# Two transformer layers, one core: three quarters of the patch embedding moved into the first attention, a sixth weight unit loaded early, a re-banked tail, another layout of the slot outputs, and constants loaded one stage sooner

**Profiler page.** The page is one execution under the profiler, slowest core; times in us unless marked ns, Lnnn a source line. Parts: engine busy times, 40 slices in busy tenths (PEclk is TensorE's granted clock), DMA queues, the critical chain, the costliest instruction groups (busy, mean ns, idle before and its releaser), DMA issues. The chain is left out here.

```text
span 983.1 us, 24044 instructions
## 1 busy us (share of the span) xinstructions
PE 781.6 (79%) x8360; PEld 655.7 (67%) x8361; DVE 569.4 (58%) x1401; ACT 425.3 (43%) x1055; POOL 361.9 (37%) x389
## 2 busy tenths in 40 slices
PE   2489999999986656565559988952489999999993
PEld 2368888888865443343436766742479999999993
DVE  1727878778752211111466888868946565656562
ACT  4436776666741211111104776545234444444441
POOL 1323444443321000000003667624765555555552
PEclk8758999999975887788858999975589999999998
DMA  9391000000001999999329000016113332323331
GB/s 281 80 427 44 3 2 2 2 2 2 2 1 34 354 427 427 424 425 429 158 65 421 1 1 0 1 44 176 49 41 54 50 53 47 53 50 49 54 48 20
DMA packets 34037, 118.09 MB, mean 120 GB/s; under 512 B 7522, under 2 KB 24324, under 8 KB 29476
## 3 DMA queue, kind: packets, MB, share of 16 engines
q1 hardware_dynamic: 23108, 104.30, 27.6%
q0 software_dynamic: 10848, 12.67, 8.0%
HBM read 105.77 MB, written 11.14 MB: 119 GB/s over the span
## 5 line engine op out<-in xcount | busy, mean ns | idle before, releaser
L1694 POOL DMA_INDIRECT out_h<-x_ys,idx x55 | 87.5, 1591 | 97.5 <-ACT x_ys L1719 89.2
L1818 PE MATMUL psum<-w_pairs,x_h_hi 128*128 x330 | 101.8, 370 | 1.6 <-DVE x_h_lo L1746 1.1
L1820 PE MATMUL psum<-w_pairs,x_h_lo 128*128 x330 | 82.8, 251 | 0.0
L1069 PE MATMUL psum<-flat,yT 64*32 64x384 f32 x672 | 47.7, 658 | 38.1 <-issue 36.8
L1746 DVE TENSOR_TENSOR x_h_lo<-psum,x_h_hi 128x384 fp32r<-128x384 f32 x110 | 56.2, 552 | 36.9 <-ACT x_h_hi L1715 36.9
L1270 POOL MEMSET b_ones<- 96x96 f32 x1 | 0.2, 179 | 201.3 <-POOLq L138 201.3
L538 POOL TENSOR_SCALAR a_u<-flat,a_mv 96x192 f32<-96x192 f32 x32 | 24.2, 757 | 133.5 <-DVE a_mv L675 133.5
L1719 ACT ACTIVATE x_ys<-x_ys,cw 128x192 f32<-128x192 f32 x55 | 25.1, 456 | 104.2 <-DVE x_ys L1757 104.2
L1818 PEld LDWEIGHTS psum<-w_pairs,x_h_hi 128*128 128x128 f32 x330 | 61.9, 188 | 3.8 <-issue 3.8
L1715 ACT ACTIVATE x_h_hi<-psum 128x384 fp32r<-128x384 f32 x110 | 48.0, 489 | 35.4 <-PE psum L1807 32.2
L1820 PEld LDWEIGHTS psum<-w_pairs,x_h_lo 128*128 128x128 f32 x330 | 62.9, 191 | 0.1
(11 more groups left out here) (265 smaller groups left out, 2283.1 us busy)
## 6 DMA issues: line engine op xcount, KB each, us to landing
flat<-in_slot_w SPq DMA_DIRECT2D x27, 2304.0 KB, 26.3
m_ring_last<-in_slot_w SPq DMA_DIRECT2D x5, 2304.0 KB, 27.0
flat<-in_moe_w SPq DMA_DIRECT2D x1, 10752.0 KB, 29.2
flat<-in_x_patches SPq DMA_DIRECT2D x4, 1536.0 KB, 15.0
out_h<-flat SPq DMA_DIRECT2D x1, 2304.0 KB, 12.2
xtab<-flat SPq DMA_DIRECT2D x4, 576.0 KB, 4.0
m_y<-in_fc_b SPq DMA_DIRECT2D x4, 384.0 KB, 12.5
x_xg<-xtab,idx POOLq DMA_INDIRECT x55
```

The costliest lines, as they stand in the source:

```text
L1069: mm = pe.matmul(b_h[n][r][B * c:B * (c + 1), :], g.yT[rows, k, SC * gr + c, :], w1[c // 2][rows, c % 2, k, n * N2:(n + 1) * N2], start=(k ...
L1694: pool.indirect_dma_start(out=A["out"][:, :], out_offset=bass.IndirectOffsetOnAxis(ap=g.idx[:, i:i + 1], axis=0), in_=ys[:, i % 2, :], in_ ...
L1818: pe.matmul(b_y[u % 2], h_hi[:, k, :], g.w_pairs[:, :, k, bass.ds(e, 1), :].rearrange("p two a d -> p two (a d)"), start=(k == 0), stop=False)
L1820: mm = pe.matmul(b_y[u % 2][:, 1, :], h_lo[:, k, :], g.w_pairs[:, 1, k, bass.ds(e, 1), :].rearrange("p a d -> p (a d)"), start=False, stop ...
```

**Timings so far.**

| | before |
|---|---|
| median of three runs | 986.32 us (984.41 to 988.2) |
| the profiled execution: its time, its span | 984.93 us, 983.1 us |
| busy TensorE / VectorE / ScalarE / GpSimd | 79% / 58% / 43% / 37% |
| mean granted TensorE clock | 0.87 of full speed |
| DMA | 118.09 MB, mean 120 GB/s |

**Reference program.**

```python
h = concat([conv(sign(x + move), sf * sign(w), stride=16, pad=1), txt], axis=1)     # 32 x 96 x 192
h = h + attn0(layernorm(h))                          # 12 heads
# slot mixture on layernorm(h): xn = rms_norm(.) * norm_weight, tok = l2_normalize(xn)
logits = einsum('sd,btd->bst', l2_normalize(slots) * scale[:, None], tok)            # 64 slots
y = einsum('btd,bst->bsd', xn, softmax(logits, axis=-1))
y = einsum('sio,bsi->bso', fc1_weight, y) + fc1_bias          # 64 x 192 x 768, own weights per slot
y = einsum('sio,bsi->bso', fc2_weight, gelu(y)) + fc2_bias
h = h + einsum('bsd,bst->btd', y, softmax(logits, axis=-2))
h = h + attn1(layernorm(h))                          # rope, causal, one head of 192
h = h + top2_experts(layernorm(h))                   # 8 experts, 192 -> 768 -> 192
```

**Change tried.**

1. embed is gone as a block. Chunk 0 is embedded at the head of attention0; chunks 1 to 3 (tiles 4 to 15) are interleaved into its first six steps, through one PSUM bank. The layer norm is made per chunk, with Ln and Exp instead of Sqrt and reciprocal. The raw patches now lie where weight units 0 to 4 go, which are loaded when the last tile is out.
2. The attention's p, vv and kT lie in the sixth ring buffer, whose weight unit is loaded during the tail of attention0. dm and dT have one buffer instead of two.
3. For the last chunk of the slot part (END), logits, turns and gather use banks freed by the attention; its products are made as items arrive, and its combine turn is put after its gather.
4. y2 and y2T have the slots (and items) innermost, so that the transpose reads and writes contiguously; the bias add and the matmuls of combine read with a stride instead.
5. attention1's constants are loaded at the end of slot_ffn's queue into a buffer of their own (late), which route reuses.

```diff
 # attention0, sync
+            for c in range(NCH):
+                sp.dma_start(x_raw[:, c, :, :],
+                             A["x_patches"][:, :, c * CHT:(c + 1) * CHT].rearrange("k p n -> p k n")).then_inc(s_x[c], 16)
+                sp.dma_start(g.h[T_IMG:T, of_part(c), :], A["txt"][of_part(c)].rearrange("b t d -> t b d")).then_inc(s_txt[c], 16)
+                if c == 0:
+                    sp.dma_start(g.ident[:, :], A["ident"]).then_inc(g.s_const, 16)
+                    load_attention0(sp, A, g)
+            sp.wait_ge(s_out, 2 * NCH * TPC)
             for n in range(NU - 1):
                 load_unit(sp, A, g, n)
+            sp.wait_ge(s_sc, B)
+            sp.wait_ge(s_pTp, NG * B)
+            sp.wait_ge(s_oTp, B)
+            load_unit(sp, A, g, NU - 1)
 # gpsimd
+            edge(0)
+            edge(1)
...
             def norm_input(b):
+                pool.wait_ge(s_nmr, b // SPC + 1)
...
+                if t == 1:
+                    edge(2)
+                if t == 4:
+                    edge(3)
 # scalar
+            sign(0, range(KC))
...
+            sign(1, range(KC))
...
+            first_scale(0)
+            sign(2, range(KC // 2))
...
+                if t == 0:
+                    sign(2, range(KC // 2, KC))
+                if t == 1:
+                    sign(3, range(KC // 2))
+                if t == 2:
+                    sign(3, range(KC // 2, KC))
+                if t in (2, 4, 6):
+                    first_scale(t // 2)
 # tensor; embedded(t) = [4 + 2t, 5 + 2t] for t in 0..5
+            def tile(n):
+                pe.wait_ge(s_edge, n // TPC + 1)
+                if n > TPC:
+                    pe.wait_ge(s_out, 2 * n)
+                for k in range(KC):
+                    mm = pe.matmul(bank_tile(n), x_sign[:, k, n * 128:(n + 1) * 128], w_sign[:, k, :],
+                                   start=(k == 0), stop=(k == KC - 1))
+                mm.then_inc(s_tile, 1)
...
                 if t < B + LAG:
                     transposes(t)
+                for n in embedded(t)[:1]:
+                    tile(n)
...
                 of_batch(t, 4, output)
+                for n in embedded(t)[1:]:
+                    tile(n)
                 of_chunk(t, 2 * CH, products)
+                if t == B + 2:
+                    last_product(B - 4)
+                if t >= B + 2:
+                    of_batch(t, LAG, last_product)
...
-                of_chunk(t, 2 * CH + 3, turn_combine)
-                if t < LAST - 2:
+                if t < B + CH:
+                    of_chunk(t, 2 * CH + 3, turn_combine)
                     of_chunk(t, 3 * CH + 2, gather)
-            gather(NQ - 1)
+                if t == B + CH:
+                    gather(END - 1)
+            gather(END)
+            turn_combine(END)
 # the last gather's waits
                 pe.wait_ge(s_dTs, q + 1)
-                if q + 1 < NQ:
+                if q + 2 < NQ:
                     pe.wait_ge(s_dsub, q + 2)
+                elif q + 2 == NQ:
+                    pe.wait_ge(s_cTs, q + 1)
                 else:
-                    pe.wait_ge(s_cTs, q + 1)
+                    pe.wait_ge(s_lg, q + 1)
 # soft_moe, slot_ffn, combine, attention1
-        g.y2 = sb("y2", [128, SH, HALF])
-        g.y2T = g.ring[2][:, 0:B * HALF].rearrange("p (b d) -> p b d", b=B)
+        g.y2 = sb("y2", [128, HALF, SH])
+        g.y2T = g.ring[2][:, 0:B * HALF].rearrange("p (d b) -> p d b", b=B)
...
-            load_unit(sp, A, g, NU - 1)
...
                 load_unit(sp, A, g, u)
+            load_attention1(sp, A, g)
...
-            v.transpose(g.y2T.rearrange("p b d -> p d b"), g.y2[:, :, :].rearrange("p s d -> p d s")).then_inc(s_y2T, 1)
+            v.transpose(g.y2T.rearrange("p d b -> p (d b)"), g.y2[:, :, :].rearrange("p d s -> p (d s)")).then_inc(s_y2T, 1)
...
-                    mm = pe.matmul(g.ps[0:T, 2 * (b % NB) + half, 0:HALF], g.combT[rows, b, :], g.y2T[rows, b, :],
+                    mm = pe.matmul(g.ps[0:T, 2 * (b % NB) + half, 0:HALF], g.combT[rows, b, :], g.y2T[rows, :, b],
```

More of the change, by code:

```diff
@@ L11 @@
 import itertools
+import math
 import numpy as np
@@ L162, in build @@
         g.lnt = sb("lnt", [T, 4, B])
+        g.late = sb("late", [128, 6 * D + 4 * D + T + 2 * NE])
+        g.a1 = dict(zip(("wqkv", "cos", "sin", "nsin", "mask", "wr"),
+                        carve(g.late, ([HALF, 2, 3 * D], [T, 2 * D], [T, D], [T, D], [T, T], [HALF, 2, NE]))))
+        g.s_a1 = sem("s_a1")
         NF = NU - 1
@@ L213, in build, with carve @@
         held.close()
+def carve(whole, shapes):
+    at = 0
+    for rows, *rest in shapes:
+        size = math.prod(rest)
+        part = whole[0:rows, at:at + size]
+        yield part if len(rest) == 1 else part.rearrange("p (a b) -> p a b", a=rest[0]) if len(rest) == 2 else (
+            part.rearrange("p (a b c) -> p a b c", a=rest[0], b=rest[1]))
+        at += size
 def layernorm_scale(eng_v, eng_s, g, s):
@@ L285, in load_unit, with load_attention1 @@
     sp.dma_start(g.ring[u % NU], src).then_inc(g.s_ring[u % NU], 16)
+def load_attention1(sp, A, g):
+    w = g.a1
+    sp.dma_start(w["wqkv"][:, :, :], A["a1_wqkv"].rearrange("(k p) n -> p k n", k=2)).then_inc(g.s_a1, 16)
+    sp.dma_start(w["cos"][:, :], A["rope_cos"]).then_inc(g.s_a1, 16)
+    sp.dma_start(w["sin"][:, :], A["rope_sin"]).then_inc(g.s_a1, 16)
+    sp.dma_start(w["nsin"][:, :], A["rope_nsin"]).then_inc(g.s_a1, 16)
+    sp.dma_start(w["mask"][:, :], A["causal"]).then_inc(g.s_a1, 16)
+    sp.dma_start(w["wr"][:, :, :], A["moe_wr"].rearrange("(k p) e -> p k e", k=2)).then_inc(g.s_a1, 16)
 def load_attention0(sp, A, g):
@@ L300, in load_attention0 @@
     sp.dma_start(w["hmask"][:, :], A["head_mask"]).then_inc(g.s_w0, 16)
[L303 to L420, removed]
@@ L430, in attention0 @@
     LAST = B + LAG + 5
+    NTOKI = B * T_IMG
+    CHT = 512
+    NCH = NTOKI // CHT
+    TPC = CHT // 128
+    SPC = CHT // T_IMG
     with ExitStack() as ctx:
@@ L442, in attention0 @@
         qT = sb("qT", [HALF, 2, 2, T])
-        kT = sb("kT", [HALF, 2, 2, 2, T])
-        vv = sb("vv", [T, 4, NH, HPAD])
-        p = sb("p", [T, 2, NH, T])
+        n_p, n_vv, n_kT = 2 * NH * T, 4 * NH * HPAD, 8 * T
+        assert n_p + n_vv + n_kT == UNIT
+        last = g.ring[NU - 1]
+        p = last[0:T, 0:n_p].rearrange("p (i h t) -> p i h t", i=2, h=NH)
+        vv = last[0:T, n_p:n_p + n_vv].rearrange("p (i h d) -> p i h d", i=4, h=NH)
+        kT = last[0:HALF, n_p + n_vv:UNIT].rearrange("p (i m a t) -> p i m a t", i=2, m=2, a=2)
         pT = sb("pT", [T, NG, HG, T])
@@ L459, in attention0 @@
         lg = sb("lg", [T, 2, CH, NS])
-        dm = sb("dm", [NS, 2, CH, T])
-        dT = sb("dT", [T, 2, CH, NS])
+        dm = sb("dm", [NS, CH, T])
+        dT = sb("dT", [T, CH, NS])
         cs = sb("cs", [T, 2, 3, CH])
         dsm = sb("dsm", [NS, 2, 3, CH])
+        sizes = (NCH * KC * CHT, KC * NTOKI // 2, KC * D, KC * D // 2, 128, D, KC, KC)
+        assert sum(sizes) <= (NU - 1) * UNIT
+        x_raw, x_sign, w_raw, w_sign, ones, sf, move, keep = (
+            g.flat[:, at - n:at] for at, n in zip(itertools.accumulate(sizes), sizes))
+        x_raw = x_raw.rearrange("p (c k n) -> p c k n", c=NCH, k=KC)
+        x_sign = x_sign.bitcast(BF16).rearrange("p (k n) -> p k n", k=KC)
+        w_raw = w_raw.rearrange("p (k e) -> p k e", k=KC)
+        w_sign = w_sign.bitcast(BF16).rearrange("p (k e) -> p k e", k=KC)
+        s_we, s_ones, s_wsign, s_wabs, s_sfps, s_sf = (
+            sem(n) for n in ("we", "ones", "wsign", "wabs", "sfps", "sf"))
+        s_x = [sem(f"x{c}") for c in range(NCH)]
+        s_txt = [sem(f"txt{c}") for c in range(NCH)]
+        s_sign, s_row, s_edge, s_tile, s_out, s_est, s_lnv, s_lnl, s_lnr, s_nmr = (
+            sem(n) for n in ("sign", "row", "edge", "tile", "out", "est", "lnv", "lnl", "lnr", "nmr"))
         s_w, s_slw = g.s_w0, g.s_slw
@@ L485, in attention0, with bank_pT, b_raw, b_lgT @@
         scores = g.ps[0:T, 3:6, 0:HG * T].rearrange("p r (h t) -> p r h t", t=T)
[L486 to L491, removed]
+        END = NQ - 1
+        def bank_pT(b, r):
+            return g.ps[0:T, (6, 4, 5)[r] if b == B - 1 else 6, 0:HG * T]
+        def b_raw(q):
+            return g.ps[0:T, 3 if q == END else 7, 0:CH * NS].rearrange("p (b s) -> p b s", b=CH)
+        def b_lgT(q):
+            return g.ps[0:NS, 1 if q == END else 7, 0:CH * T].rearrange("p (b t) -> p b t", b=CH)
+        def b_dT(q):
+            return g.ps[0:T, 4 if q == END else 7, 0:CH * NS].rearrange("p (b s) -> p b s", b=CH)
+        def b_cT(q):
+            return g.ps[:, 5 if q == END else 7, 0:CH * T].rearrange("p (b t) -> p b t", b=CH)
+        def b_y(q):
+            return g.ps[:, 3 if q == END else 7, 0:CH * KQ * SH].rearrange("p (b k s) -> p b k s", b=CH, k=KQ)
         block = ctx.enter_context(nc.Block())
@@ L507, in of_chunk, with of_part, embedded, bank_tile @@
                 stage(q)
+        def of_part(c):
```

(171 more changed lines are left out.)

55 lines of the change are left out of this document (21 added, 34 removed).

**Estimate beforehand.** The prediction took five stages behind barriers as the bound, so savings add: head 12, tail 3, slot networks 5.5, transpose 2, constants 5, together 27.5 us, giving 959 us, range 949 to 969.

**Effect.**

| | before | after |
|---|---|---|
| median | 987.26 us (984.41 to 991.48, 4 runs) | 959.46 us (956.14 to 962.02, 4 runs) |
| the profiled execution: its time, its span | 984.93 us, 983.1 us | 959.00 us, 957.2 us |
| busy TensorE / VectorE / ScalarE / GpSimd | 79% / 58% / 43% / 37% | 81% / 60% / 44% / 38% |
| mean granted TensorE clock | 0.87 | 0.877 |

What follows compares the result with a forecast made beforehand.

Steps and rivals of the forecast that it cites:

- the head: Start of the kernel to attention's first steps: input normalised about 20 us earlier, less 8 to 10 for tiles; net 12 us.
- the attention's tail: End of the first attention: last gather no longer behind the combine copy, no wait for the previous yT copy; 3 us.
- the slot networks: slot_ffn: follows the DMA, full at 425 GB/s; one 2.36 MB weight unit fewer in the stream saves 5.5 us.
- a transpose: Transpose of the slot outputs, 3,072 elements: 5.44 us falls to about 3.5 when contiguous; 2 us.
- constants: Start of attention1: its first matmul, after 10.63 us idle on a DMA, can start about 5 us earlier.
- what the interleaved tiles add to the attention's first steps: Attention's first six steps: twelve tiles on TensorE, 95% busy at clock 0.51, 0.88 us each, give back 8 to 10 us.
- The forecast's counter-case: Embedding work on ScalarE and GpSimd delays first steps 20 us, strided operand doubles combine; about 990 us, slower by over 0.5%: 0.02.
- The strided operand: Combine, in the slower case: its matmuls double, set the pace and stretch that 19.5 us stage to twice its length.

**Why the sum was right and its terms were not.**

The forecast was 959 us, by 12 us at the head, 3 in the attention's tail, 5.5 in the slot networks, 2 for a transpose, 5 for constants. Measured: 959.46 us, ratio 0.9713 (0.9666 to 0.976). The main cause was named rightly and sized 7 us too low; the slot networks, 3.9 us short, and the stages after them, 3.8 us longer where no change was forecast, made up for it. That the sum fits this closely is luck.

**The head, 19.0 us instead of 12: the main cause.** Embedding three of four chunks inside the attention's first steps lets the attention begin after one chunk. Its first input transpose moved from 50.6 to 28.5 us, where the forecast had 20 us of advance. With the interleaving alone undone the kernel took 977.8 us, 18.4 more than the changed kernel, with the first transpose at 50.8 us again and the third item from the end reached at 274.6 us (274.3 before, 255.3 in the changed kernel): the head's gain is the overlap, and merging the blocks, arranged chunk after chunk, gave none by itself.

The step that failed is what the interleaved tiles add to the attention's first steps. The forecast priced them on TensorE at the half clock of the kernel before, at 0.88 us a tile, and let the steps grow by the 8 to 10 us that this makes. The tiles' matmuls did take 9.9 us of TensorE (four tiles at 1.12 to 1.17 us, eight at 0.66), but the steps grew by only 3.1: the sixth item's values matmuls start 58.3 us after the first input transpose, for 55.2 before, and from there on both kernels keep one pace. What the forecast had wrong is that the steps would stay at half clock. The granted clock rose to 1.0 at about 38 us, some 10 us into the attention, where the kernel before stayed at 0.50 for 28 us; and from then on the pace was set, by the busy shares, by VectorE, 33.7 us busy of the 36 from 40 to 76 us (TensorE 30.2), which scales the tiles and takes their statistics. The forecast's counter-case, ScalarE and GpSimd holding the steps up by 20 us, did not come.

So part of the head's gain goes with a better clock, and how large a part stays open. The kernel before has 22.6 us of matmul time at half clock between 52 and 76 us; by estimate from that, at most 11 us would have gone there at full clock. What lifts the clock was not found. Filling TensorE's idle time ahead of the attention in the kernel before gave 985.4 us (before: 985.8), with the clock at 0.98 ahead of the first steps and at 0.50 again within them. Holding its weight loads back gave 985.2 (before: 986.4), still at 0.50 to 78 us. Adding 13 MB of loads to the changed kernel's first steps gave 958.9, still at 1.0 from 38 us. By the Trainium skill, page "TensorE: Matmul & The Clock Gate", Part 1, section "What's actually happening", half rate is the default and activity on TensorE releases it. The changed kernel agrees, while the kernel before does not: by its matmul records 22.6 us of 24 busy, all at 0.50.

**The slot networks, 1.6 us instead of 5.5.** The term itself was about right: with the sixth unit's load put back this stage took 6.5 us more than in the changed kernel (the whole kernel 965.9 us, 6.4 more). What the forecast left out is that the rest of the change costs this stage 4.9 us. Of the 3.9 us that were missed, 2.0 are in the landing of the last unit: its 96 matmuls start 159.6 us into the stage, for 163.1 before, so 3.5 us sooner and not 5.5. Another 1.6 are in those matmuls, which took 3.74 us for 2.19: behind a wait of 5.0 us, for 1.8, their granted clock was 0.57, for 1.00. The last bias add, now strided, took 0.89 us for 0.56, the remaining 0.3. The constants, 0.78 MB in flight together with the last units, are not the reason: with them loaded at the second attention's start again the last unit's matmuls still start 159.2 us into the stage, and the stage is only 0.5 us shorter. What else delays the last unit stays open.

**The constants, 5 us in their place, and at most half of it in the end.** The second attention's first input transpose follows the end of the slot outputs' transpose 5.0 us sooner, as forecast. But the load of the experts' weights used to go out 2.2 us ahead of that first input transpose, behind the constants, and now goes out 0.3 us after it: the compute starts sooner against its load. ScalarE waits 2.6 us for it, and the second attention and the routing take 201.3 us for 198.6. With the constants loaded late again the kernel took 959.9 us, 0.4 more than the changed one (2.3 by the two profiles); no such wait appears, and the second attention and the routing take 199.7. So 1.6 of those 2.7 us go with the earlier constants, and the other 1.1 stay open. The forecast had put no change there.

**As forecast, by the profiles; neither part was undone alone.** The tail, 2.0 us of 3: the last gather no longer waits for the combine copy. Its length also goes with the clock: in two kernels with this same tail, one without the interleaving and one with the sixth unit's load put back, the mean granted clock there was 0.68 and 0.71 for 0.60, and the tail took 36.7 and 36.3 us for 39.8. The transpose, 5.44 to 3.38 us, as estimated. The strided operand did not slow the adding of the slot outputs: its 128 matmuls span 15.66 us in both kernels, with VectorE busy 15.0 us of that; what the operand by itself costs TensorE does not show.

**Open.** The experts' last stretch is 1.1 us longer. In the profiles of the changed kernel and of the four made from it GpSimd waits 13 to 16 us there for its scatters to the output, in those of the kernel before and of the two made from it 3 to 6. The reason was not tried.

**What to carry to other kernels.**

Price work that is moved into another stage on the engine that will be full there, and at the clock that stage will have: here the clock of the stage rose and VectorE, not TensorE, was the fullest engine. When a wait is removed, look at which load was issued behind it: the compute starts sooner and the load does not. Undo each part alone: a sum can be right with two wrong terms.

**What the runs showed of the hardware that was not expected.**

TensorE's granted clock stayed at 0.50 for 24 us at 93 to 95% busy in three kernels, and in a fourth it fell there from 0.98 at 78% busy to 0.50 at 95%; with the bf16 tiles among the same fp32 matmuls it rose at 36 to 39 us in four others. DMA traffic made no difference to it, none (1 GB/s) or full (397 GB/s). In two kernels whose programs are the same there, the attention's tail took 39.8 us at a mean granted clock of 0.60 and 36.7 at 0.68. VectorE's `STREAM_TRANSPOSE` of 3,072 elements a partition took 5.44 us with strided operands and 3.38 us with contiguous ones.
